# The first experts' slot list from bf16 one-hot products of coded token numbers, and a read-back in four pieces on two queues

## The chip, the core and the metric

One core of a Trainium2 chip runs the whole program in one launch. The metric is the device time of a launch in microseconds (us). TensorE (PE) multiplies matrices, VectorE (DVE) and ScalarE (ACT) work elementwise, GpSimd (POOL) issues the indirect transfers here, and SyncE (SP) issues the plain ones. SBUF is the memory on the core, PSUM the one that TensorE writes.

## The reference, cut to what matters

Two decoder layers of attention, a mixing step and experts, on x of 8 x 256 tokens of 256 numbers. The change is in the experts of the first layer (`L0_ffn`): each token takes the 4 best of 16 experts.

```python
def _L0_ffn_ref(x, router_w, expert_bias, gate_proj, up_proj, down_proj):
    logits = jnp.einsum('bsh,eh->bse', x, router_w) + expert_bias
    scores = jax.nn.softmax(logits, axis=-1)
    top_w, top_idx = jax.lax.top_k(scores, 4)
    top_w = top_w / jnp.sum(top_w, axis=-1, keepdims=True)
    g = jnp.einsum('bsh,khe->bske', x, gate_proj)
    u = jnp.einsum('bsh,khe->bske', x, up_proj)
    act = jax.nn.silu(g) * u
    out = jnp.einsum('bske,keh->bskh', act, down_proj)
    sel = jnp.take_along_axis(out, top_idx[..., None], axis=2)
    return jnp.sum(sel * top_w[..., None], axis=2)
...
x = x + _L0_ffn_ref(_layernorm(x, axis=-1), L0_ffn_router_w, ...)
```

## The kernel before

The program is a row of stages, each a block whose engines meet at a barrier at its end. `routed_experts` is the third stage of layer 0. With T = 2048 tokens, P = 128 partitions, NT = 16 token tiles (a tile is 128 tokens), E0 = 16 experts and TOPK0 = 4 choices, it sorts the 8192 (token, choice) pairs by expert into slots, an expert's slots rounded up to whole tiles of 128. TILES = 79 such slot tiles are always worked on; slots that no pair fills read and add a spare zero row.

- *Routing.* PE forms the logits, DVE takes the best 8 of 16 per token, and prefix sums by bf16 matmuls give each pair its slot number (`slot`).
- *Slot list* (lines 1181 to 1209). A slot number is split into its tile (`hi`) and its lane in the tile (`lo`). For each token tile i, DVE writes for each choice j a one-hot matrix of lanes (`lanes`, 128 columns) and a one-hot matrix of slot tiles multiplied by the token's number plus one (`tiles`, 79 columns), eight instructions in f32. PE multiplies them and sums all 64 products in one PSUM tile (line 1030): at lane l and slot tile e stands the token's number plus one, or 0. There are four buffers of each matrix; `tiles_made` tells PE that a pair is written, `placed` tells DVE that its buffer is free. Meanwhile DVE works out which expert owns each slot tile (`over`, `owner`, `ids`, `pick`), and then turns the PSUM tile into `index`, the row that each slot reads; empty slots get one of 128 spare rows.
- *Expert loop.* POOL waits for `index`, fetches the rows of a slot tile by an indirect transfer (`moe_xs`, six ahead), and adds the weighted result `moe_y` back by an indirect adding transfer to one of two sums in HBM (`acc[0]`, which starts as x, and `acc[1]`, which starts as zero), by turns. PE, ACT and DVE do the two projections between.
- *Read-back.* When all adds have landed, SP loads `acc[0]` into `k.x` and `acc[1]` into `rows`, sequence by sequence, 16 transfers of 256 KB (lines 971 to 974). DVE waits for all of them (`back`) and adds the two in 8 instructions (line 1239). A layer norm follows behind the barrier.

The order on every engine is the order in which the code is written; there is no scheduler. `Chain.link` makes the next DVE instruction wait for the one before.

## Time and profile before

| | us |
|---|---|
| median of 3 runs | 4484.63 |
| lowest, highest | 4478.69, 4495.13 |
| the profiled execution | 4505.4 |
| its span, first to last instruction | 4503.6 |

The profile is of one execution. A start in the timeline is microseconds from the first instruction. The stage of the change runs from about 849 to 1215 us. Of an engine's row, the bracket at the end gives its idle time just ahead and what ended it. A granted clock of 0.50 is 1.2 GHz on TensorE, 1.00 is 2.4 GHz.

### The profile page before, as it was taken

How to read it: one execution, taken by the hardware profiler on the slowest of the kernel's cores; microseconds unless marked ns; L12 is line 12 of the kernel's file. 1: busy time of each engine (PE TensorE's matmuls, PEld its weight loads, DVE VectorE, ACT ScalarE, POOL GpSimd, SP SyncE). 2: the span in 40 equal slices, each digit the busy share in tenths (PEclk: the TensorE clock that was granted, in tenths of full speed). 3: DMA queues.
4: the chain of work that ended last, by engine and by line, in shares of the span. 5: the costliest groups of instructions: out<-in, count | busy, mean ns of one | idle time of the engine just before them, and what ended most of it. 6: DMA issues, size and time to landing. Idle time of an engine off the chain costs nothing. (4 is left out here: it accounts for less than half of the span.)

```text
span 4503.6 us, 58245 instructions
## 1 busy us (share of the span) xinstructions
...
## 2 busy tenths in 40 slices
...
DMA packets 225351, 152.21 MB, mean 34 GB/s; under 512 B 125496, under 2 KB 211702, under 8 KB 224096
## 3 DMA queue, kind: packets, MB, share of 16 engines
...
q8 instruction: 100, 1.64, 0.1%
...
## 5 line engine op out<-in xcount | busy, mean ns | idle before, releaser
L1869 DVE SCALAR_TENSOR_TENSOR dl_y<-ps,dl_taps,dl_y 128x255 f32<-128x255 f32 (+2 forms) x1536 | 653.0, 475 | 130.6 <-ACT dl_y L1765 126.4
L1600 PE MATMUL ps<-xnT,dl_wkqv 128*128 128x256 f32 x2048 | 544.8, 392 | 29.0 <-DVE dl_lp L1912 23.3
L1600 PEld LDWEIGHTS ps<-xnT,dl_wkqv 128*128 128x128 f32 x2048 | 370.4, 194 | 81.2 <-issue 38.2
L366 POOL TENSOR_TENSOR at_rs<-at_ss,mhalf 128x15 f32<-128x15 f32 x32 | 125.5, 3921 | 745.8 <-DVE at_ss L553 745.8
L1523 POOL TENSOR_TENSOR dl_rn<-dl_n,mhalf 128x4 f32<-128x4 f32 x128 | 173.3, 1354 | 553.0 <-DVE dl_n L1885 553.0
L452 PE MATMUL ps<-at_shared,at_v 128*128 128x256 f32 (+2 forms) x1280 | 315.7, 380 | 4.6 <-ACT at_shared L676 0.2
L1765 ACT ACTIVATE dl_y<-ps,dl_taps 128x256 f32<-128x256 f32 x512 | 260.2, 560 | 106.2 <-PE ps L1600 106.2
L428 PE MATMUL ps<-at_kT,at_qT 128*128 128x320 f32 (+2 forms) x1024 | 271.2, 397 | 2.8 <-ACT at_kT L658 2.8
L1541 POOL TENSOR_TENSOR dl_inv_u<-dl_inv_u,dl_inv_tmp 64x30 f32<-64x30 f32 (+14 forms) x480 | 259.0, 540 | 37.6
L452 PEld LDWEIGHTS ps<-at_shared,at_v 128*128 128x128 f32 (+1 forms) x1280 | 211.1, 190 | 89.3 <-issue 64.0
L392 PE MATMUL ps<-at_wq,at_xb 128*128 (+1 forms) x512 | 246.1, 614 | 4.5 <-POOL at_xb L360 2.4
L442 PE MATMUL ps<-ident,at_probs 128*128 128x128 f32 (+1 forms) x1152 | 173.8, 283 | 96.3 <-DVE at_probs L587 93.1
L460 PE MATMUL ps<-at_wo,at_oT 128*128 (+1 forms) x1024 | 234.8, 382 | 18.7 <-ACT at_oT L681 18.7
L1625 PE MATMUL ps<-dl_wo,dl_z 128*128 128x256 f32 x1024 | 243.2, 380 | 0.0
L1538 POOL TENSOR_TENSOR dl_inv_tmp<-dl_inv_u,dl_inv_a 64x30 f32<-64x30 f32 (+14 forms) x480 | 232.9, 485 | 24.7
L358 POOL COPY at_xb<-xnT 128x512 f32 (+1 forms) x64 | 38.9, 609 | 566.5 <-PE ps L400 561.7
L1773 ACT ACTIVATE dl_z<-dl_y 128x512 f32<-128x512 f32 x256 | 161.5, 631 | 185.2 <-DVE dl_y L1869 185.2
L442 PEld LDWEIGHTS ps<-ident,at_probs 128*128 128x128 f32 (+1 forms) x1152 | 124.1, 135 | 169.5 <-DVE at_probs L587 156.3
L1611 PE MATMUL ps<-dl_z 128*128 128x512 f32 (+1 forms) x512 | 225.4, 523 | 0.0
L460 PEld LDWEIGHTS ps<-at_wo,at_oT 128*128 128x128 f32 x1024 | 189.4, 190 | 54.7 <-issue 27.5
L428 PEld LDWEIGHTS ps<-at_kT,at_qT 128*128 128x128 f32 x1024 | 175.1, 191 | 70.8 <-ACT at_kT L658 13.7
L570 DVE TENSOR_REDUCE at_mx<-ps 128x2 f32<-128x640 f32 x128 | 105.6, 825 | 180.6 <-PE ps L428 177.1
...
## 6 DMA issues: line engine op xcount, KB each, us to landing
dl_grow<-decay_rows SPq DMA_DIRECT2D x128, 128.0 KB, 3.0
...
delta_diag<-dl_lp SPq DMA_DIRECT2D x512, 8.0 KB, 1.5
dl_diag<-delta_diag_tt SPq DMA_DIRECT2D x512, 8.0 KB, 1.7
...
```

What stands on the lines that cost most here:

```text
L392: last = nc.tensor.matmul(k.ps[h][:, t, :], xb[h][:, c, t * P:(t + 1) * P], wq[:, c, ds(group(u) * (G * HD), G * HD)], start=c == 0, stop= ...
L428: last = nc.tensor.matmul(o[:, 0:nk], qT[h][:, r, t * P:(t + 1) * P], kT[h][:, 0:nk], start=True, stop=cross)
L442: last = nc.tensor.transpose(slot(h, (r % 2) * 4 + pieces[j])[0:w, t * P:(t + 1) * P], probs[h][:, (r % 2) * TB + t, j * P:j * P + w], k.i ...
L452: last = nc.tensor.matmul(slot(h, (r % 2) * 4 + 3)[:, c0:S], v[h][0:w, j, :], pT[h][0:w, r % 2, j, c0:S], start=j == 0, stop=j == KT - 1)
L460: last = nc.tensor.matmul(slot(h, t), oT[h][:, hh, t * P:(t + 1) * P], wo[:, ds(group(u) * G + hh, 1), :], start=hh == 0, stop=hh == G - 1)
L1538: nc.gpsimd.tensor_tensor(tmp, inv_u[:, 0:i, i:i + 1].to_broadcast([GP, i, w]), inv_a[:, i:i + 1, i + 1:Q32].to_broadcast([GP, i, w]), ALU ...
L1541: nc.gpsimd.tensor_tensor(inv_u[:, 0:i, i + 1:Q32], inv_u[:, 0:i, i + 1:Q32], tmp, ALU.subtract)\
L1600: last = nc.tensor.matmul(bank(h, m // 2, (m % 2) * S, (m % 2 + 1) * S), wkqv[h][:, c, m * P:(m + 1) * P], k.xnT[:, c, u.seq * S:(u.seq + ...
L1611: last = nc.tensor.matmul(bank(h, blk, 0, 2 * (S - blk * P)).rearrange("p (a s) -> p a s", a=2), z[h][:, 0, blk * P:(blk + 1) * P], z[h][: ...
L1625: last = nc.tensor.matmul(bank(h, 3, t * D, (t + 1) * D), z[h][:, 2 + m, t * P:(t + 1) * P], wo[h][:, m, :], start=m == 0, stop=m == 1)
L1765: last = nc.scalar.activation(y[h][:, m, :], bank(h, m // 2, (m % 2) * S, (m % 2 + 1) * S), ACT.Identity, bias=taps[h][:, m, KC:KC + 1], s ...
L1869: last = nc.vector.scalar_tensor_tensor(y[h][:, m, back:S], bank(h, m // 2, (m % 2) * S, (m % 2 + 1) * S - back), taps[h][:, m, KC - 1 - b ...
```

## The change

In the slot list, the one-hot matrices become bf16, and one DVE instruction writes the four choices of a token tile at once: `lanes` as a comparison over 4 x 128 columns, `tiles` as one over 4 x 79. Both compare a row of bf16 numbers 0 to 127 (`iotab`), repeated for each choice, with a value per choice, repeated along the columns (`lob`, `hib`). A token's number is coded as 2^i (1 + p / 128), i being its token tile and p its partition, which bf16 holds exactly. ACT multiplies the one-hot `tiles` by the code (`tile_codes`, 128 x 316, new semaphores `coded` and `codes_ready`), and PE multiplies `lanes` with `tile_codes`, now in bf16. Since the upper 16 bits of the f32 result are 128 (127 + i) + p, the token's number is read off them as an integer (`found_code`), less 127 x 128. The codes, `iotab` and `empty_at` are made by 18 DVE instructions at the stage's start, ahead of the wait for the router.

In the read-back, SP loads `acc[0]` in four transfers of 512 KB and ACT loads `acc[1]` in four of its own, each after all adds have landed; a semaphore per quarter lets DVE add quarter by quarter, in four instructions of 1024 columns.

```diff
@@ -23,6 +23,7 @@
 U32 = mybir.dt.uint32
+U16 = mybir.dt.uint16
 ALU = mybir.AluOpType
...
 AX_X = mybir.AxisListType.X

@@ -880,19 +881,21 @@
     MAGIC = 12582912.0
+    CODE = 127.0 * P
     RX, RH, RY, AHEAD = 8, 2, 4, 6
...
     summed, counted = k.sem("moe_summed"), k.sem("moe_counted")
-    tiles_made = k.sem("moe_tiles")
+    tiles_made, coded, codes_ready = k.sem("moe_tiles"), k.sem("moe_coded"), k.sem("moe_codes")
     placed, index_ready, ids_ready = k.sem("moe_placed"), k.sem("moe_index"), k.sem("moe_ids")
...
     y_ready, added = k.sem("moe_y_ready"), [k.lasting_sem(f"moe_added{q}") for q in range(2)]
-    back, joined = k.sem("moe_back"), k.sem("moe_joined")
+    PARTS, NP = 4, NT // 4
+    back, joined = [k.sem(f"moe_back{c}") for c in range(PARTS)], k.sem("moe_joined")
     xtab = nc.dram_tensor("expert_rows", (ROWS, W), F32, kind="Internal").ap()
...
     with ExitStack() as st:

@@ -915,11 +918,14 @@
         table = sb("table", [P, NT, E0])
-        slot, hi, lo = sb("slot", [P, NT, TOPK0]), sb("hi", [P, NT, TOPK0]), sb("lo", [P, NT, TOPK0])
-        ident_row = sb("ident_row", [P, NT])
-        lanes = [sb(f"lanes{i}", [P, TOPK0, P]) for i in range(4)]
-        tiles = [sb(f"tiles{i}", [P, TOPK0, TILES]) for i in range(4)]
-        pad_row = sb("pad_row", [P, TILES])
+        slot, hi = sb("slot", [P, NT, TOPK0]), sb("hi", [P, NT, TOPK0])
+        hib, lob = sb("hib", [P, NT, TOPK0], BF16), sb("lob", [P, NT, TOPK0], BF16)
+        iotab, code = sb("iotab", [P, P], BF16), sb("code", [P, NT])
+        lanes = [sb(f"lanes{i}", [P, TOPK0, P], BF16) for i in range(4)]
+        tiles = [sb(f"tiles{i}", [P, TOPK0, TILES], BF16) for i in range(4)]
+        tile_codes = [sb(f"tile_codes{i}", [P, TOPK0, TILES], BF16) for i in range(4)]
+        found, found_code = sb("found", [P, TILES]), sb("found_code", [P, TILES])
+        empty_at, empty = sb("empty_at", [P, 1]), sb("empty", [P, TILES])
         index = sb("index", [P, TILES], U32)
...
         owner = sb("owner", [P, TILES])

@@ -969,9 +975,9 @@
                     sp.wait_ge(added[q], 16 * ((TILES + 1 - q) // 2))
-                for b in range(B):
-                    for q, to in enumerate((k.x[:, TB * b:TB * b + TB, :], rows[:, TB * b:TB * b + TB, 0:D])):
-                        sp.dma_start(to, acc[q][S * b:S * b + S].rearrange("(t p) d -> p t d", p=P)).then_inc(back, 16)
+                for c in range(PARTS):
+                    sp.dma_start(k.x[:, NP * c:NP * c + NP, :],
+                                 acc[0][P * NP * c:P * NP * (c + 1)].rearrange("(t p) d -> p t d", p=P)).then_inc(back[c], 16)
 
...
             def _(pool):

@@ -1025,9 +1031,9 @@
                 for i in range(NT):
-                    pe.wait_ge(tiles_made, i + 1)
+                    pe.wait_ge(coded, i + 1)
                     for j in range(TOPK0):
-                        last = nc.tensor.matmul(k.ps[0][:, 1, 0:TILES], lanes[i % 4][:, j, :], tiles[i % 4][:, j, :],
+                        last = nc.tensor.matmul(k.ps[0][:, 1, 0:TILES], lanes[i % 4][:, j, :], tile_codes[i % 4][:, j, :],
                                                 start=i == 0 and j == 0, stop=i == NT - 1 and j == TOPK0 - 1)
...
 

@@ -1090,6 +1096,13 @@
                 nc.scalar.activation(ex[:, :, :], ex[:, :, :], ACT.Exp).then_inc(exps_done, 1)
+                act.wait_ge(codes_ready, 1)
+                for i in range(NT):
+                    act.wait_ge(tiles_made, i + 1)
+                    if i >= 4:
+                        act.wait_ge(placed, i - 3)
+                    nc.scalar.activation(tile_codes[i % 4][:, :, :], tiles[i % 4][:, :, :], ACT.Copy,
+                                         scale=code[:, i:i + 1]).then_inc(coded, 1)
 
...
                     act.wait_ge(up_ready, i + 1)

@@ -1117,12 +1130,22 @@
                         weigh(i - 2)
+                for q in range(2):
+                    act.wait_ge(added[q], 16 * ((TILES + 1 - q) // 2))
+                for c in range(PARTS):
+                    act.dma_start(rows[:, NP * c:NP * c + NP, 0:D],
+                                  acc[1][P * NP * c:P * NP * (c + 1)].rearrange("(t p) d -> p t d", p=P)).then_inc(back[c], 16)
 
...
                 dve.wait_ge(loaded, 96)
+                nc.vector.tensor_copy(iotab[:, :], iota[:, :])
+                nc.vector.tensor_scalar(empty_at[:, :], pidx[:, :], CODE + T, None, ALU.add)
+                for i in range(NT):
+                    last = nc.vector.tensor_scalar(code[:, i:i + 1], pidx[:, :], float(2 ** i) / P, float(2 ** i), ALU.mult, ALU.add)
+                last.then_inc(codes_ready, 1)
                 dve.wait_ge(routed, 1)
...
                                                 bias[:, :].unsqueeze(1).to_broadcast([P, NT, E0]), ALU.add))

@@ -1180,18 +1203,15 @@
                 ch.link(nc.vector.tensor_scalar(hi[:, :, :], hi[:, :, :], MAGIC, MAGIC, ALU.add, ALU.subtract))
-                ch.link(nc.vector.scalar_tensor_tensor(lo[:, :, :], hi[:, :, :], -float(P), slot[:, :, :], ALU.mult, ALU.add))
-                ch.link(nc.vector.tensor_scalar(ident_row[:, :], iota[:, 0:NT], float(P), pidx[:, 0:1], ALU.mult, ALU.add))
-                ch.link(nc.vector.tensor_scalar(ident_row[:, :], ident_row[:, :], 1.0, None, ALU.add))
+                nc.vector.tensor_copy(hib[:, :, :], hi[:, :, :])
+                ch.link(nc.vector.scalar_tensor_tensor(lob[:, :, :], hi[:, :, :], -float(P), slot[:, :, :], ALU.mult, ALU.add))
                 for i in range(NT):
...
                         dve.wait_ge(placed, i - 3)
-                    for j in range(TOPK0):
-                        nc.vector.tensor_scalar(lanes[i % 4][:, j, :], iota[:, :], lo[:, i, j:j + 1], None, ALU.is_equal)
-                    for j in range(TOPK0):
-                        last = nc.vector.tensor_scalar(tiles[i % 4][:, j, :], iota[:, 0:TILES], hi[:, i, j:j + 1],
-                                                       ident_row[:, i:i + 1], ALU.is_equal, ALU.mult)
-                    last.then_inc(tiles_made, 1)
+                    nc.vector.tensor_tensor(lanes[i % 4][:, :, :], iotab[:, :].unsqueeze(1).to_broadcast([P, TOPK0, P]),
+                                            lob[:, i, :].unsqueeze(2).to_broadcast([P, TOPK0, P]), ALU.is_equal)
+                    nc.vector.tensor_tensor(tiles[i % 4][:, :, :], iotab[:, 0:TILES].unsqueeze(1).to_broadcast([P, TOPK0, TILES]),
+                                            hib[:, i, :].unsqueeze(2).to_broadcast([P, TOPK0, TILES]), ALU.is_equal).then_inc(tiles_made, 1)
 
...
                                                 iota[:, 0:TILES].unsqueeze(2).to_broadcast([P, TILES, E0]), ALU.is_le))

@@ -1202,11 +1222,10 @@
                 dve.wait_ge(placed, NT)
-                ch.link(nc.vector.tensor_scalar(pad_row[:, :], k.ps[0][:, 1, 0:TILES], 0.0, T + 1.0, ALU.is_equal, ALU.mult))
-                nc.vector.tensor_scalar(owner[:, :], k.ps[0][:, 1, 0:TILES], 0.5, None, ALU.is_lt)
-                ch.link(nc.vector.tensor_tensor(pad_row[:, :], pad_row[:, :], k.ps[0][:, 1, 0:TILES], ALU.add))
-                ch.link(nc.vector.tensor_scalar(owner[:, :], owner[:, :], pidx[:, 0:1], -1.0, ALU.mult, ALU.add))
-                nc.vector.tensor_tensor(index[:, :], pad_row[:, :], owner[:, :], ALU.add).then_inc(index_ready, 1)
+                ch.link(nc.vector.tensor_copy(found[:, :], k.ps[0][:, 1, 0:TILES]))
+                ch.link(nc.vector.tensor_copy(found_code[:, :], found[:, :].bitcast(U16).rearrange("p (e t) -> p e t", t=2)[:, :, 1]))
+                ch.link(nc.vector.tensor_scalar(empty[:, :], found_code[:, :], 0.5, empty_at[:, 0:1], ALU.is_lt, ALU.mult))
+                nc.vector.scalar_tensor_tensor(index[:, :], found_code[:, :], -CODE, empty[:, :], ALU.add, ALU.add).then_inc(index_ready, 1)
 
...
                     dve.wait_ge(turned, i + 1)

@@ -1233,11 +1252,11 @@
                     gate(i)
-                dve.wait_ge(back, 32 * B)
-                for b in range(B):
-                    xt = k.x[:, TB * b:TB * b + TB, :]
-                    nc.vector.tensor_tensor(xt, xt, rows[:, TB * b:TB * b + TB, 0:D], ALU.add).then_inc(joined, 1)
-                dve.wait_ge(joined, B)
+                for c in range(PARTS):
+                    dve.wait_ge(back[c], 32)
+                    xt = k.x[:, NP * c:NP * c + NP, :]
+                    nc.vector.tensor_tensor(xt, xt, rows[:, NP * c:NP * c + NP, 0:D], ALU.add).then_inc(joined, 1)
+                dve.wait_ge(joined, PARTS)
 
```

What stands on DVE in the slot list, from the last step of the slot numbers on, before (the names are those above, the digit is the buffer):

```order
L1183 SCALAR_TENSOR_TENSOR moe_lo<-moe_hi,moe_slot 128x64 [waits moe_chain_m]
L1184 TENSOR_SCALAR moe_ident_row<-moe_iota,moe_pidx 128x16 [waits moe_chain_m]
L1185 TENSOR_SCALAR moe_ident_row<-moe_ident_row 128x16 [waits moe_chain_m]
L1190 TENSOR_SCALAR moe_lanes0<-moe_iota,moe_lo 128x128 [waits moe_chain_m]
L1190 TENSOR_SCALAR moe_lanes0<-moe_iota,moe_lo 128x128 x3
L1192 TENSOR_SCALAR moe_tiles0<-moe_iota,moe_hi,moe_ident_row 128x79 x4
L1190 TENSOR_SCALAR moe_lanes1<-moe_iota,moe_lo 128x128 x4
L1192 TENSOR_SCALAR moe_tiles1<-moe_iota,moe_hi,moe_ident_row 128x79 x4
L1190 TENSOR_SCALAR moe_lanes2<-moe_iota,moe_lo 128x128 x4
L1192 TENSOR_SCALAR moe_tiles2<-moe_iota,moe_hi,moe_ident_row 128x79 x4
L1190 TENSOR_SCALAR moe_lanes3<-moe_iota,moe_lo 128x128 x4
L1192 TENSOR_SCALAR moe_tiles3<-moe_iota,moe_hi,moe_ident_row 128x79 x4
```

And in the changed kernel:

```order
L1206 CAST moe_hib<-moe_hi 128x64 [waits moe_chain_m]
L1207 SCALAR_TENSOR_TENSOR moe_lob<-moe_hi,moe_slot 128x64
L1211 TENSOR_TENSOR moe_lanes0<-moe_iotab,moe_lob 128x512 [waits moe_chain_m]
L1213 TENSOR_TENSOR moe_tiles0<-moe_iotab,moe_hib 128x316
L1211 TENSOR_TENSOR moe_lanes1<-moe_iotab,moe_lob 128x512
L1213 TENSOR_TENSOR moe_tiles1<-moe_iotab,moe_hib 128x316
L1211 TENSOR_TENSOR moe_lanes2<-moe_iotab,moe_lob 128x512
L1213 TENSOR_TENSOR moe_tiles2<-moe_iotab,moe_hib 128x316
L1211 TENSOR_TENSOR moe_lanes3<-moe_iotab,moe_lob 128x512
L1213 TENSOR_TENSOR moe_tiles3<-moe_iotab,moe_hib 128x316
L1211 TENSOR_TENSOR moe_lanes0<-moe_iotab,moe_lob 128x512 [waits moe_placed_m]
L1213 TENSOR_TENSOR moe_tiles0<-moe_iotab,moe_hib 128x316
```

Eight instructions per token tile have become two, the wait on `placed` (`moe_placed_m`) stands ahead of `lanes` from the fifth token tile on, in both, and the two `ident_row` instructions are gone. On ACT, between the exponentials of the router and the expert loop, before:

```order
L1092 ACTIVATE moe_ex<-moe_ex 128x64 [waits moe_shifted_m]
L1098 ACT_TABLE_LOAD
L1098 ACTIVATE moe_sg0<-ps0 128x224 [waits moe_up_ready_m]
L1104 COPY moe_hT0<-ps1 112x256 [waits moe_h_turned_m]
L1098 ACTIVATE moe_sg1<-ps0 128x224 [waits moe_up_ready_m]
L1104 COPY moe_hT1<-ps1 112x256 [waits moe_h_turned_m]
L1098 ACTIVATE moe_sg0<-ps0 128x224 [waits moe_act_ready_m,moe_up_ready_m]
```

And in the changed kernel, the last five of the 16 copies and what follows:

```order
L1104 ACTIVATE moe_tile_codes3<-moe_tiles3,moe_code 128x316 [waits moe_placed_m,moe_tiles_m]
L1104 ACTIVATE moe_tile_codes0<-moe_tiles0,moe_code 128x316 [waits moe_placed_m,moe_tiles_m]
L1104 ACTIVATE moe_tile_codes1<-moe_tiles1,moe_code 128x316 [waits moe_placed_m,moe_tiles_m]
L1104 ACTIVATE moe_tile_codes2<-moe_tiles2,moe_code 128x316 [waits moe_placed_m,moe_tiles_m]
L1104 ACTIVATE moe_tile_codes3<-moe_tiles3,moe_code 128x316 [waits moe_placed_m,moe_tiles_m]
L1111 ACT_TABLE_LOAD
L1111 ACTIVATE moe_sg0<-ps0 128x224 [waits moe_up_ready_m]
L1117 COPY moe_hT0<-ps1 112x256 [waits moe_h_turned_m]
L1111 ACTIVATE moe_sg1<-ps0 128x224 [waits moe_up_ready_m]
```

Sixteen copies stand between the exponentials and the table load; from the fifth on they wait for `placed` as well. The table load, for the `sg` instructions, stood directly behind the exponentials. The read-back on SP before:

```order
L969 DMA expert_rows<-moe_rows 128x16x272 [waits moe_weighed_m]
L974 DMA x<-expert_sums0 128x2x256 [waits moe_added1,moe_added0]
L974 DMA moe_rows<-expert_sums1 128x2x256
L974 DMA x<-expert_sums0 128x2x256
L974 DMA moe_rows<-expert_sums1 128x2x256
L974 DMA x<-expert_sums0 128x2x256
```

In the changed kernel on SP, with the stage's last stores ahead:

```order
L972 DMA expert_sums1<-moe_zero 128x256
L973 DMA expert_rows<-moe_zero 128x272
L975 DMA expert_rows<-moe_rows 128x16x272 [waits moe_weighed_m]
L979 DMA x<-expert_sums0 128x4x256 [waits moe_added1,moe_added0]
L979 DMA x<-expert_sums0 128x4x256 x3
```

And on ACT, behind the last tiles of the expert loop:

```order
L1124 ACTIVATE moe_y0<-ps1,moe_wcol 128x256 [waits moe_added0,moe_taken_m,moe_down_ready_m]
L1117 COPY moe_hT0<-ps1 112x256 [waits moe_down_ready_m,moe_h_turned_m]
L1124 ACTIVATE moe_y1<-ps1,moe_wcol 128x256 [waits moe_added1,moe_taken_m,moe_down_ready_m]
L1124 ACTIVATE moe_y2<-ps1,moe_wcol 128x256 [waits moe_added0,moe_taken_m,moe_down_ready_m]
L1136 DMA moe_rows<-expert_sums1 128x4x256 [waits moe_added1,moe_added0]
L1136 DMA moe_rows<-expert_sums1 128x4x256 x3
```

Before there are sixteen of these transfers on SP. Half of the bytes have moved to ACT, and each queue waits for both sums.

## Rows read from the trace of the kernel before

**Rows 1.** The page of the profiled execution, its head.
```profile
span 4503.6 us, 58245 instructions
```

**Rows 2.** Timeline: start, duration, engine, line, operation, count, idle time before; slot list.
```profile
873.70 1.43 DVE L1140 TENSOR_TENSOR moe_eq<-moe_iota,moe_atf 128x256 f32<-128x256 f32 x4
...
881.74 0.37 SPq L969 DMA_DIRECT2D expert_rows<-moe_rows  x1
...
886.91 0.22 DVE L1183 SCALAR_TENSOR_TENSOR moe_lo<-moe_hi,moe_slot 128x64 f32<-128x64 f32 x1
...
887.65 0.88 DVE L1190 TENSOR_SCALAR moe_lanes<-moe_iota,moe_lo 128x128 f32<-128x128 f32 x4
...
889.36 0.87 DVE L1190 TENSOR_SCALAR moe_lanes<-moe_iota,moe_lo 128x128 f32<-128x128 f32 x4
...
889.50 27.60 PE L1030 MATMUL ps<-moe_tiles,moe_lanes 128*128 128x79 f32 x128 [10.72 <-DVE moe_tiles L1192]
...
914.91 1.48 DVE L1196 TENSOR_TENSOR moe_over<-moe_ends,moe_iota 128x1264 f32<-128x1264 f32 x1
...
919.78 0.24 DVE L1205 TENSOR_SCALAR moe_pad_row<-ps 128x79 f32<-128x79 f32 x1
...
921.93 1.24 POOL L987 DMA_INDIRECT moe_xs<-expert_rows,moe_index  x1 [71.33 <-DVE moe_index L1209]
```

**Rows 3.** Timeline of the read-back.
```profile
1193.76 0.37 SPq L974 DMA_DIRECT2D x<-expert_sums  x1
...
1202.12 0.89 SPq L974 DMA_DIRECT2D moe_rows<-expert_sums  x1
1209.07 4.91 DVE L1239 TENSOR_TENSOR x<-x,moe_rows 128x512 f32<-128x512 f32 x8 [26.47 <-DMA moe_rows<-expert_sums]
```

**Rows 4.** Busy time by stretch: length, PE, PEld, DVE, ACT, POOL, clock, DMA share, GB/s.
```profile
889.50:893.00 3.50, 3.50 (x17) 3.50 (x17) 3.50 (x18) 0.00 (x0) 0.00 (x0) 0.50 0.00 1
...
933.00:937.00 4.00, 3.40 (x8) 1.71 (x7) 0.81 (x4) 0.63 (x2) 0.00 (x0) 0.50 0.00 0
...
941.00:945.00 4.00, 4.00 (x18) 2.43 (x17) 0.91 (x4) 1.19 (x4) 2.71 (x2) 1.00 0.26 31
```

**Rows 5.** Groups by shape, read-back: count, busy us, mean ns, idle before.
```profile
L1239 DVE TENSOR_TENSOR x<-x,moe_rows 128x512 f32<-128x512 f32 x8 | 4.9, 684 | 26.5 <-DMA moe_rows<-expert_sums 26.5
```

**Rows 6.** Groups by shape, 847 to 921.5 us.
```profile
L1140 DVE TENSOR_TENSOR moe_eq<-moe_iota,moe_atf 128x256 f32<-128x256 f32 x4 | 1.4, 420 | 0.0
...
L1148 DVE TENSOR_TENSOR moe_scan<-moe_scan 128x256 bf16<-128x256 bf16 x4 | 1.2, 292 | 0.1
...
L1127 DVE TENSOR_TENSOR moe_lg<-ps,moe_bias 128x256 f32<-128x256 f32 x1 | 0.4, 425 | 23.2 <-PE ps L1015 23.2
```

**Rows 7.** Groups by shape, whole kernel, one row each of DVE, ACT and PE.
```profile
L2220 DVE TENSOR_TENSOR sp_mc<-sp_mc,sp_m 128x128 bf16<-128x128 bf16 x15 | 3.4, 226 | 0.5
...
L1779 ACT ACTIVATE dl_sq<-dl_z 128x512 f32<-128x512 f32 x128 | 81.0, 632 | 12.7 <-DVE dl_z L1879 12.7
...
L2183 PE MATMUL ps<-sp_m,sp_trib 128*128 128x128 bf16 x16 | 3.4, 312 | 19.9 <-DVEq L2221 19.9
```

**Rows 8.** DMA issues, 848 to 925 us: KB each, median us to landing.
```profile
expert_rows<-moe_rows SPq DMA_DIRECT2D x1, 2176.0 KB, 8.5
```

**Rows 9.** Timeline of the expert loop's start, TensorE and POOL.
```profile
930.86 3.35 PE L1054 MATMUL ps<-moe_wgu,moe_xT 128*128 x4 [0.60 <-DVE moe_xT L1215]
...
935.67 3.35 PE L1054 MATMUL ps<-moe_wgu,moe_xT 128*128 x4 [0.60 <-DVE moe_xT L1215]
...
941.92 1.64 POOL L996 DMA_INDIRECT expert_sums<-moe_y,moe_index  x1 [10.84 <-ACT moe_y L1111]
...
945.24 1.59 POOL L996 DMA_INDIRECT expert_sums<-moe_y,moe_index  x1 [0.31 <-issue]
```

**Rows 10.** Busy time by stretch, read-back; columns as in group 4.
```profile
1195.00:1203.00 8.00, 0.00 (x0) 0.00 (x0) 0.00 (x0) 0.00 (x0) 0.00 (x0) 0.50 0.96 302
1203.00:1207.00 4.00, 0.00 (x0) 0.00 (x0) 0.00 (x0) 0.00 (x0) 0.00 (x0) 0.50 1.09 371
```

## The prediction

> **What bounds the kernel now.** The profiled execution has a span of 4503.6 us [rows 1] and took 4505.4 us as timed; the three unprofiled runs have a median of 4484.6 us (4478.7 to 4495.1). I make the sum in microseconds of the trace and take it off the median, since 20 us lie between the two and the saving is a fixed number of microseconds. The stages of this program follow each other behind barriers, so what matters is which wait ends last inside the stage that the change touches. I read the timeline of the first experts' stage (about 847 to 1215 us), then the busy times by stretch, then the groups by shape, then the DMA rows.
>
> Three parts of that stage are in series. (1) The slot list: VectorE (DVE) writes one-hot matrices, TensorE multiplies them, 16 token tiles one after the other, from 887.65 to 914.91 us; then the tile owners and finally the index, on which GpSimd (POOL) had waited 71.33 us [rows 2]. (2) The expert loop of 79 tiles from 921.93 us, where POOL issues a fetch and an add per tile. (3) The read-back: first issue at 1193.76 us, the eight additions start at 1209.07 us, and nothing else runs [rows 3]. The change shortens (1) and (3) and leaves (2) alone.
>
> In (1) two engines are limits at once. DVE starts a token tile every 889.36 - 887.65 = 1.71 us, without a gap, and TensorE needs 27.60 us for its 128 passes (64 products, each of f32 being two passes), 1.73 us a tile [rows 2]; its row of busy time is full, 3.50 of 3.50 us, at half clock, 1.2 GHz [rows 4]. So neither a faster DVE nor a faster TensorE alone would give anything near the whole; the change makes both shorter.
>
> **The slot list, DVE.** Per token tile eight instructions become two: a comparison over 128x512 and one over 128x316. Two-input instructions of these sizes are in the trace in f32: the eight 128x512 additions take 4.91 us at 684 ns each [rows 3, 5], so a start every (4.91 - 0.68) / 7 = 0.604 us. Four 128x256 comparisons, of just this kind (a row repeated against one element repeated), take 1.43 us at 420 ns [rows 2, 6], so a start every 0.337 us. That is 1.04 ns per column, and 316 columns come to 0.400 us. One tile is 1.00 us if the bf16 comparison runs at the f32 rate.
> Does it? bf16 instructions with dense operands are faster here: 292 ns at 256 columns and 226 ns at 128 [rows 6, 7], 0.52 ns a column, which would give starts every 0.34 and 0.24 us, 0.59 us a tile. These two are my ends: 16 x 1.00 = 16.1 us, or 16 x 0.59 = 9.4 us, in place of 27.3 us. I take 1.00, because the row of the same form, 420 ns for 256 columns, is at one column per 1.04 ns, and the dense bf16 rows have no operand that repeats one element along the columns. Saved: 27.3 - 16.1 = **11.2 us**.
> The Trainium skill bears on this point: "Vector Engine (DVE) Microarchitecture Reference", section 5.1, says that a two-source instruction takes the packed two-per-cycle mode only if the innermost step of every operand is one, and that a 2-byte element read again and again was tried on trn2 and ran at 1x. By that rule the tile is 1.00 us; without it, with bf16 alone as the condition, 0.59 us. No row of the kernel before has such an operand in bf16.
>
> **Its links.** The product now needs a coded copy of the second matrix from ScalarE (ACT). A 128x512 ACT instruction from SBUF takes 632 ns [rows 7], so 128x316 takes less than that, under the 1.00 us of DVE; ACT is otherwise idle here. TensorE has 4 bf16 passes a tile; sixteen bf16 products of 128x128 keep it busy 3.4 us in all [rows 7], 0.21 us each, so at most 0.85 us a tile. Both stay under DVE's pace. DVE waits for `placed` of four tiles earlier, 4.0 us of room, against about 0.6 + 0.9 us for ACT and TensorE plus their signals. After the last tile the owners and `pick` take 919.78 - 914.91 = 4.87 us on DVE [rows 2]; they cover what ACT and TensorE still owe, before and now. If the cover were gone, at most 1.5 us would show.
>
> **Small edits.** In front of the loop three chained instructions of 64 or 16 columns go from 886.91 to 887.65 us [rows 2]; two replace them, the first unchained: 0.3 us saved. The index takes five instructions of some 0.24 us [rows 2]; now four: 0.2 us saved. The 18 new preparations (a cast of 128 columns, 17 of one column) stand ahead of the router's wait, where DVE was idle 23.2 us [rows 6]: nothing, even at 0.25 us each = 4.5 us after the constants have landed. ACT's table load for the expert loop moves behind its 16 copies; it has the 4.87 us plus the first fetch as cover, and costs nothing. Together with the 11.2 us the index is ready **11.7 us** earlier. Nothing else is then late: the token rows were issued at 881.74 us and landed 8.5 us later, at 890.2 [rows 2, 8], well before the new index at about 909 us.
>
> **The expert loop.** POOL waits 10.84 us for the first result, then adds every 945.24 - 941.92 = 3.3 us [rows 9]; the loop is its instruction issue and moves as a block. TensorE starts it at half clock: up-projections at 930.86 and 935.67 us, 4.8 us apart [rows 9], and full clock, 2.4 GHz, by 941 us [rows 4]. If that rise falls one tile earlier or later, the loop moves by 4.8 - 3.3 = 1.5 us either way; I put zero in the sum.
>
> **The read-back.** Before: 15.3 us from first issue to the start of the additions, then 4.9 us, 20.2 us in all [rows 3]. Two things change. First, the additions: they wait for a quarter at a time, so only the last (128x1024) follows the last transfer. From the 1.04 ns per column it is 0.684 + 512 x 0.00104 = 1.2 us; 3.7 us saved, provided the quarters land in order. Second, eight transfers of 512 KB on two queues instead of sixteen of 256 KB on one. The 4.2 MB flowed at 302 GB/s for 8 us, while SP was still issuing (its last at 1202.12 us), and at 371 GB/s after [rows 3, 10]. If all flows at 371 GB/s, it takes 11.3 us; with the same 1.2 us at the start and 1.0 us at the end, 13.6 us instead of 15.3. Ends: zero gain of transfer (3.7 us in all) and 371 GB/s throughout (3.7 + 1.7 = 5.4 us). Issue by ACT does not occur near here; if its start were 1 us slower than SP's, the sum is 4.4 us. I take **5.4 us**, as the faster rate begins where the issuing ends and four issues per queue are over in some 2 us.
> Here a rule of the skill speaks against the change: "DMA: Bandwidth & Descriptors", rules for kernel authors, says that spreading transfers over SP and ACT does not help bandwidth, since they share the same 16 engines. By it the second part is nothing and the saving is 3.7 us. The trace half agrees: the engines were busy 0.96 of the time even at 302 GB/s [rows 10].
>
> **Sum.** 11.7 + 5.4 = 17.1 us: 4484.6 - 17.1 = **4467.5 us**, 0.38% less. The profiled span would be about 4486.5 us. A measurement of this kernel can tell some 0.5% (22.4 us) from no change, so the likely result is "within 0.5%".
>
> **Rivals.**
> - *Packed comparisons.* bf16 at two columns a cycle in spite of the repeated element: another 16 x 0.41 = 6.6 us, so 4460.9 us, 0.53% less. For it the 292 ns rows, against it the form of the operand. Chance 0.12.
> - *The read-back gains only the additions.* Two queues share the engines; 3.7 instead of 5.4 us: 4469.2 us. Chance 0.25; it changes no sign.
> - *A slower chain in the slot list.* If ACT's copy and its signals held each tile at 1.7 us, part (1) would gain only 0.5 us, and the sum would be 4478.7 us. It needs ACT at nearly three times its row. Chance 0.04.
> - *The slow side: a cold TensorE.* The full matmul load of 887 to 917 us is now bf16 and less than half as long. Were it needed for the rise of the clock in the expert loop, every tile at half clock would cost 1.5 us over POOL's pace. From 12 extra such tiles on the saving is gone; at 30, 45 us are lost against 17.1 saved, 4512.5 us. Against it: the clock was still 0.50 after that full load, and rose only between 937 and 941 us, when the loop's own matmuls had run for four tiles [rows 4, 9]. Chance 0.02.
> - *The forecast* has the rest, 0.57, and with the read-back rival 0.82.
>
> **How the numbers follow.** Forecast and read-back rival lie at 4467 to 4469 us, 16 us under the median. The runs of before alone spread over 16 us, so the median of a few runs can be 6 us off, and a difference of two such medians more. That puts a sixth of their 0.82 beyond 0.5% faster (0.15) and leaves 0.66 within. Packed comparisons give 0.07 faster and 0.05 within; the slow chain 0.04 within; the cold TensorE 0.02 slower, and another 0.01 by the spread. Faster 0.22, same 0.75, slower 0.03. The range: 4460.9 - 6 = 4455 at the low end, and 4469.2 plus 1.5 (clock) plus 1 (ACT's issue) plus the spread, 4481, at the high one.
>
> **What would show it.** In the changed trace: the comparisons at about 684 and 480 ns and a start of `lanes` every 1.00 us (rival: 424 and 323 ns, 0.59 us); the index some 22 us after the first `lanes` of the stage, at about 909 us; TensorE with gaps between groups of four; the first fetch about 12 us earlier; an unchanged 272 us from first fetch to first read-back issue; the additions ending about 15 us after that issue, with 370 GB/s all through. It is wrong if ACT's copies wait for `placed`, if DVE shows idle time before `lanes`, if the quarters land together at the end, or if the granted clock of the loop's first 30 us is another.

## The result, and the profile after

| | before | changed |
|---|---|---|
| median of 22 runs each, us | 4487.2 (4475.4 to 4501.6) | 4477.8 (4460.8 to 4491.5) |
| ratio with 95% interval | | 0.9975 [0.9967, 0.9984] |
| profiled execution, us | 4505.4 (span 4503.6) | 4479.2 (span 4477.4) |
| first `lanes` to first fetch, trace | 34.3 | 22.8 |
| first fetch to first read-back issue | 271.8 | 269.9 |
| first read-back issue to end of the additions | 20.2 | 15.5 |

The change makes the kernel 0.25% faster (0.16 to 0.33%), about 11 us of 4487, against 17.1 forecast: within 0.5%, as forecast, and a real gain.

The timeline of the slot list after the change (start, duration, engine, line, operation, shapes, count, idle time before):

```profile
884.12 0.20 DVE L1206 CAST moe_hib<-moe_hi 128x64 bf16<-128x64 f32 x1
884.23 0.22 DVE L1207 SCALAR_TENSOR_TENSOR moe_lob<-moe_hi,moe_slot 128x64 bf16<-128x64 f32 x1
...
892.48 0.68 DVE L1211 TENSOR_TENSOR moe_lanes<-moe_iotab,moe_lob 128x512 bf16<-128x512 bf16 x1
892.59 0.56 ACT L1104 ACTIVATE moe_tile_codes<-moe_tiles,moe_code 128x316 bf16<-128x316 bf16 x1 [0.44 <-DVE moe_tiles L1213]
893.08 0.48 DVE L1213 TENSOR_TENSOR moe_tiles<-moe_iotab,moe_hib 128x316 bf16<-128x316 bf16 x1
...
893.21 0.45 PE L1036 MATMUL ps<-moe_tile_codes,moe_lanes 128*128 128x79 bf16 x4 [0.55 <-ACT moe_tile_codes L1104]
893.48 0.68 DVE L1211 TENSOR_TENSOR moe_lanes<-moe_iotab,moe_lob 128x512 bf16<-128x512 bf16 x1
...
900.48 1.47 DVE L1216 TENSOR_TENSOR moe_over<-moe_ends,moe_iota 128x1264 f32<-128x1264 f32 x1
...
901.17 1.28 ACT L1111 ACT_TABLE_LOAD   x1
...
905.34 0.24 DVE L1225 COPY moe_found<-ps 128x79 f32<-128x79 f32 x1
...
907.30 1.24 POOL L993 DMA_INDIRECT moe_xs<-expert_rows,moe_index  x1 [59.00 <-DVE moe_index L1228]
```

These rows answer to [rows 2]. `lanes` starts at 892.48 and again at 893.48: one token tile per 1.00 us, where it was 1.71. ACT and PE show idle time before each of their instructions (0.44 and 0.55 us), DVE none: DVE alone sets the pace now. POOL waited 59.00 us for the index instead of 71.33. The same stretch grouped by shape (count, busy us, mean ns, idle before), which answers to [rows 5, 6]:

```profile
L1211 DVE TENSOR_TENSOR moe_lanes<-moe_iotab,moe_lob 128x512 bf16<-128x512 bf16 x16 | 10.9, 682 | 0.0
L1104 ACT ACTIVATE moe_tile_codes<-moe_tiles,moe_code 128x316 bf16<-128x316 bf16 x16 | 8.9, 557 | 21.2 <-DVE moe_tiles L1213 21.2
L1213 DVE TENSOR_TENSOR moe_tiles<-moe_iotab,moe_hib 128x316 bf16<-128x316 bf16 x16 | 7.6, 477 | 0.0
```

682 ns in bf16 for 128x512 is the 684 ns of the f32 additions in [rows 5]: the narrower type bought nothing here.

The read-back, timeline, which answers to [rows 3]:

```profile
1177.20 2.60 SPq L979 DMA_DIRECT2D x<-expert_sums  x4
1177.20 2.69 ACTq L1136 DMA_DIRECT2D moe_rows<-expert_sums  x4
1182.78 1.23 DVE L1258 TENSOR_TENSOR x<-x,moe_rows 128x1024 f32<-128x1024 f32 x1 [16.71 <-DMA moe_rows<-expert_sums]
1186.24 1.23 DVE L1258 TENSOR_TENSOR x<-x,moe_rows 128x1024 f32<-128x1024 f32 x1 [2.24 <-DMA moe_rows<-expert_sums]
1189.17 1.23 DVE L1258 TENSOR_TENSOR x<-x,moe_rows 128x1024 f32<-128x1024 f32 x1 [1.71 <-DMA moe_rows<-expert_sums]
1191.51 1.23 DVE L1258 TENSOR_TENSOR x<-x,moe_rows 128x1024 f32<-128x1024 f32 x1 [1.12 <-DMA moe_rows<-expert_sums]
```

The quarters land in order, each addition is shorter than the wait ahead of it, and only the last, 1.23 us, follows the last landing. From issue to last landing it is 1191.51 - 1177.20 = 14.3 us (before 15.3, forecast 13.6); to the end of the additions 15.5 us. Seven other traces with this read-back have 14.6 to 14.8 us to the last landing, and four others with the old one 14.6 to 15.3, so the landing moved by about 0.4 us rather than 1.0: 14.67 in the mean of eight against 15.04 of five. The busy times by stretch (length, PE, PEld, DVE, ACT, POOL, clock, DMA share, GB/s) show why. After:

```profile
1177.20:1178.60 1.40, 0.00 (x0) 0.00 (x0) 0.00 (x0) 0.00 (x0) 0.00 (x0) 0.50 0.52 18
1178.60:1179.80 1.20, 0.00 (x0) 0.00 (x0) 0.00 (x0) 0.00 (x0) 0.00 (x0) 0.50 0.49 162
1179.80:1182.80 3.00, 0.00 (x0) 0.00 (x0) 0.03 (x1) 0.00 (x0) 0.00 (x0) 0.50 1.08 377
1182.80:1186.20 3.40, 0.00 (x0) 0.00 (x0) 1.20 (x1) 0.00 (x0) 0.00 (x0) 0.50 1.10 359
1186.20:1189.20 3.00, 0.00 (x0) 0.00 (x0) 1.25 (x2) 0.00 (x0) 0.00 (x0) 0.50 1.10 357
```

The same view before, for stretches that start as far behind the first issue:

```profile
1193.76:1195.20 1.44, 0.00 (x0) 0.00 (x0) 0.00 (x0) 0.00 (x0) 0.00 (x0) 0.50 0.11 30
1195.20:1196.40 1.20, 0.00 (x0) 0.00 (x0) 0.00 (x0) 0.00 (x0) 0.00 (x0) 0.50 1.01 339
```

In the second stretch, from 1.4 to 2.6 us behind the first issue, the one queue of before already moved 339 GB/s and the two queues of after 162. Other traces repeat it: 342 and 347 GB/s with the old read-back (before_again, slots_only), 80 and 96 with the new one (after_again, back_only). Afterwards the two hold about 358 GB/s from 5.6 us on, under the 371 of [rows 10].

The start of the expert loop, which answers to [rows 9]; timeline of PE:

```profile
911.85 3.35 PE L1060 MATMUL ps<-moe_wgu,moe_xT 128*128 x4 [0.61 <-DVE moe_xT L1234]
916.23 3.35 PE L1060 MATMUL ps<-moe_wgu,moe_xT 128*128 x4 [0.60 <-DVE moe_xT L1234]
920.87 1.77 PE L1060 MATMUL ps<-moe_wgu,moe_xT 128*128 x4 [0.60 <-DVE moe_xT L1234]
```

And the busy times by stretch, which answer to [rows 4] (the clock stands third from the end):

```profile
912.00:916.00 4.00, 3.63 (x6) 1.47 (x6) 0.34 (x1) 0.36 (x1) 3.09 (x4) 0.50 0.41 108
917.00:921.00 4.00, 3.40 (x9) 1.68 (x8) 0.69 (x2) 0.63 (x2) 0.00 (x0) 0.63 0.12 35
921.00:925.00 4.00, 4.00 (x16) 2.45 (x17) 1.09 (x7) 1.11 (x3) 0.00 (x0) 1.00 0.00 0
```

The clock is at 2.4 GHz by 921 us, 9 us behind the loop's first up-projection, with a lighter load of PE ahead of it than before. Two up-projections ran at half clock, 3.35 us each. In the first trace of before it was three (the third is the one at 935.67 in [rows 9]):

```profile
926.48 3.35 PE L1054 MATMUL ps<-moe_wgu,moe_xT 128*128 x4 [0.61 <-DVE moe_xT L1215]
...
940.40 1.67 PE L1054 MATMUL ps<-moe_wgu,moe_xT 128*128 x4
```

### The profile page after: what moved, and what is told of

It reads as the page before. It is cut to its first block and busy times, and to the rows that moved or that the text cites. A ratio compares the mean times of both kernels' runs of the same rounds, so it can differ in the third digit from the quotient of the medians.

```text
span 4477.4 us, 58055 instructions
## 1 busy us (share of the span) xinstructions
PE 3525.5 (79%) x17510; PEld 2721.9 (61%) x17510; DVE 2715.0 (61%) x7849; ACT 1622.4 (36%) x4134; POOL 1555.9 (35%) x2243
```

## The experiments

The theory was the prediction's: the change takes 11.7 us out of the slot list because DVE and TensorE both get faster, and 5.4 us (3.7 and 1.7) out of the read-back. The rivals: one part gives it all; only one engine was the limit; the gain exists in the trace but not in the time.

The stage times below are read from the traces the same way as the table at the top.

### One part at a time

**slots_only** is the changed kernel with the old read-back; **back_only** is the kernel before with the new one:

```diff
-                for c in range(PARTS):
-                    sp.dma_start(k.x[:, NP * c:NP * c + NP, :], ...
+                for b in range(B):
+                    for q, to in enumerate((k.x[:, TB * b:TB * b + TB, :], rows[:, TB * b:TB * b + TB, 0:D])):
...
```

> The changed slot list with the old read-back (sixteen transfers on SP, eight additions at the end). Theory A (the two parts save what the traces of the two kernels show, and the rest of the missing time is scatter of the later stages): 11.8 us from the slot list plus up to 1.9 us from the start of the expert loop, so 12 to 14 us less than before, ratio 0.9970; in the trace the time from the first lanes instruction to the first fetch is 22.8 us against 34.3. Rival B (the slot list's saving is partly paid back in later stages): 5 to 8 us less than before, ratio 0.9985, with the same 22.8 us in the trace.

Measured: ratio 0.9977 [0.9964, 0.9989], 5 to 16 us; from `lanes` to the fetch 22.8 us.

> The old slot list with the changed read-back (four transfers of 512 KB on SP and four on ACT, additions by quarters). Theory A: 4.7 us less than before, ratio 0.9990, 15.5 us from the first issue to the end of the last addition against 20.2. Rival B (the transfers on ACT's queue cost the following stages): 0 to 2 us less than before, the same 15.5 us in the trace. Together with the run of the slot list alone the two savings should add up to that of the whole change if A holds.

Measured: ratio 0.9986 [0.9975, 0.9997], 1 to 11 us; read-back 16.0 us (expected 15.5), `lanes` to the fetch 34.3 us. So each part is faster by itself, by 0.23% (10 us) and 0.14% (6 us). The intervals are too wide to tell either theory from its rival B, that later stages pay part of the saving back. The sum of the two, some 17 us, lies inside the interval that the whole gives in its second measurement:

> The changed kernel once more, word for word, on the chip of the other three, for a second trace. Theory A (scatter of the later stages): 22.8 us from the first lanes to the first fetch and 15.5 us for the read-back again, while the length of the following delta stage differs from that of the first trace by several us with the granted clock. Rival B (the change lengthens the delta stage): the delta stage, from the load of dl_wab to the load of the second at_wq, lasts again some 7 us longer than the 1739.5 us of the kernel before, whatever the clock.

Measured: ratio 0.9971 [0.9957, 0.9985], 13.0 us (6.7 to 19.3). Neither part gives it all.

On the rival of that run: the delta stage right behind the experts, from the load of `dl_wab` to that of the second `at_wq`, took 1741.5 us here, 1746.6 in the first trace of the changed kernel and 1739.5 in that of before. Over all fourteen traces it is 1732.9 to 1749.6 us; it is 1734.6 to 1735.7 where its granted clock is 0.98, and 1749.6 where it is 0.96. So the 7 us are not the change's. A smaller part is not ruled out: the four traces of kernels with both old parts have a mean of 1736.3 us, the ten others 1740.7.

### Which engine limited the slot list

**eight_coded** leaves DVE's eight instructions a tile as they were, but lets them write the coded bf16 matrix, so that TensorE's products are bf16 and ACT has nothing to do:

```diff
-                    nc.vector.tensor_tensor(lanes[i % 4][:, :, :], iotab...
-                    nc.vector.tensor_tensor(tiles[i % 4][:, :, :], iotab...
+                    for j in range(TOPK0):
+                        nc.vector.tensor_scalar(lanes[i % 4][:, j, :], iota[:, :], lo[:, i, j:j + 1], None, ALU.is_equal)
+                    for j in range(TOPK0):
+                        last = nc.vector.tensor_scalar(tile_codes[i % 4][:, j, :], iota[:, 0:TILES], hi[:, i, j:j + 1],
+                                                       code[:, i:i + 1], ALU.is_equal, ALU.mult)
+                    last.then_inc(tiles_made, 1)
```

**merged_f32** does the reverse: the two merged comparisons and ACT's codes, all in f32, so that TensorE keeps its 128 passes (with three buffers instead of four, and the codes written in place, for lack of room).

```diff
-        lanes = [sb(f"lanes{i}", [P, TOPK0, P], BF16) for i in range(4)]
-        tiles = [sb(f"tiles{i}", [P, TOPK0, TILES], BF16) for i in range(4)]
-        tile_codes = [sb(f"tile_codes{i}", [P, TOPK0, TILES], BF16) for i in range(4)]
+        lanes = [sb(f"lanes{i}", [P, TOPK0, P]) for i in range(3)]
+        tiles = [sb(f"tiles{i}", [P, TOPK0, TILES]) for i in range(3)]
+        tile_codes = tiles
```

> The changed kernel with its bf16 products, but DVE's eight instructions per token tile as before: lanes from the f32 row against an f32 scalar, and the coded tile in one instruction of two scalars, so that ACT does nothing here. Theory (two limits at once): DVE needs 1.71 us a tile as before, TensorE 0.5, and the time from the first lanes to the first fetch is 34.0 us, at most 0.5 less than before. Rival (TensorE was the limit, DVE only followed it): DVE's instructions run closer together and the time falls to 25 us or less.

> The changed kernel with all matrices of the slot list in f32 again: two merged comparisons per token tile and ACT's coding, but products of f32. For want of room there are three buffers, and ACT codes the tile in place. Theory (two engines were limits at once): TensorE needs 1.73 us a tile as before, so DVE, at 1.00 us a tile, waits for placed and the products end about 28 us after the first; the time from the first lanes to the first fetch is 34 to 36 us, nothing gained over the 34.3 of before. Rival (DVE alone was the limit): 22.8 us as in the change.

Timeline of eight_coded:

```profile
886.16 0.87 DVE L1205 TENSOR_SCALAR moe_lanes<-moe_iota,moe_lo 128x128 bf16<-128x128 f32 x4
...
886.30 0.45 PE L1036 MATMUL ps<-moe_tile_codes,moe_lanes 128*128 128x79 bf16 x4 [1.25 <-DVE moe_tile_codes L1207]
886.94 1.01 DVE L1207 TENSOR_SCALAR moe_tile_codes<-moe_iota,moe_hi,moe_code 128x79 bf16<-128x79 f32 x4
887.86 0.87 DVE L1205 TENSOR_SCALAR moe_lanes<-moe_iota,moe_lo 128x128 bf16<-128x128 f32 x4
```

Timeline of merged_f32:

```profile
888.68 0.69 DVE L1211 TENSOR_TENSOR moe_lanes<-moe_iotab,moe_lob 128x512 f32<-128x512 f32 x1
889.69 0.68 DVE L1211 TENSOR_TENSOR moe_lanes<-moe_iotab,moe_lob 128x512 f32<-128x512 f32 x1
...
890.48 27.59 PE L1036 MATMUL ps<-moe_tiles,moe_lanes 128*128 128x79 f32 x128 [10.30 <-ACT moe_tiles L1104]
...
894.21 0.69 DVE L1211 TENSOR_TENSOR moe_lanes<-moe_iotab,moe_lob 128x512 f32<-128x512 f32 x1 [0.62 <-PE ps L1036]
...
895.92 0.69 DVE L1211 TENSOR_TENSOR moe_lanes<-moe_iotab,moe_lob 128x512 f32<-128x512 f32 x1 [0.62 <-PE ps L1036]
```

With bf16 products alone DVE still starts a tile every 887.86 - 886.16 = 1.70 us, and PE now idles 1.25 us a tile; `lanes` to the fetch stays at 34.1 us. With merged f32 comparisons alone DVE waits 0.62 us a tile for PE, whose 27.59 us are unchanged; the pace is 895.92 - 894.21 = 1.71 us and the phase 32.1 us. That is under the 34 to 36 us expected: DVE runs up to three tiles ahead of PE, so it ends its last tile 25.3 us after its first start and not 27.3, and the tile owners follow from there; PE's last product, at 918.07 us, is done before DVE wants it at 918.86. The change needs both parts: either alone gives 0.2 or 2.1 us of the 11.5. (Each kernel was timed once, at 4477.0 and 4478.7 us, which says nothing at this size; both have the new read-back.) The first three comparisons of merged_f32 came every 1.00 us, 0.68 us each, until the buffers were full: f32 and bf16 cost DVE the same in this form.

### Would packed comparisons have been possible?

**choices_inner** stores the matrices with the choice innermost, so that no operand of the comparison repeats an element along its innermost dimension; PE then reads its operands with a step of four elements. The same values are computed.

```diff
-        lanes = [sb(f"lanes{i}", [P, TOPK0, P], BF16) for i in range(4)]
+        lanes = [sb(f"lanes{i}", [P, P, TOPK0], BF16) for i in range(4)]
-                    nc.vector.tensor_tensor(lanes[i % 4][:, :, :], iotab[:, :].unsqueeze(1).to_broadcast([P, TOPK0, P]),
-                                            lob[:, i, :].unsqueeze(2).to_broadcast([P, TOPK0, P]), ALU.is_equal)
+                    nc.vector.tensor_tensor(lanes[i % 4][:, :, :], iotab[:, :, :],
+                                            lob[:, i, :].unsqueeze(1).to_broadcast([P, P, TOPK0]), ALU.is_equal)
...
-                        last = nc.tensor.matmul(k.ps[0][:, 1, 0:TILES], lanes[i % 4][:, j, :], tile_codes[i % 4][:, j, :],
+                        last = nc.tensor.matmul(k.ps[0][:, 1, 0:TILES], lanes[i % 4][:, :, j], tile_codes[i % 4][:, :, j],
```

> The changed kernel with the four choices as the innermost dimension of lanes, tiles and tile_codes, so that no operand of the two comparisons repeats one element along its innermost dimension; everything else as in the change. Theory (the form of the operand, not bf16 as such, sets the rate): the comparisons over 512 and 316 columns fall from 682 and 477 ns to about 424 and 323 ns, a tile from 1.00 us to 0.6 us, where DVE and ACT (557 ns a copy) are about equal; 5.5 to 6.5 us less than the changed kernel. Rival (the comparison runs one column a cycle in bf16 whatever the operands): 682 and 477 ns as before, no change. A second rival: TensorE reads its columns at a step of four elements and becomes the limit; then its group of four products lasts over 0.6 us and DVE waits for it.

Measured: ratio 0.9946 [0.9929, 0.9963]. Groups by shape in its slot list:

```profile
L1104 ACT ACTIVATE moe_tile_codes<-moe_tiles,moe_code 128x316 bf16<-128x316 bf16 x16 | 8.9, 559 | 14.4 <-DVE moe_tiles L1213 14.2
L1036 PE MATMUL ps<-moe_tile_codes,moe_lanes 128*128 128x79 bf16 x58 | 6.9, 258 | 11.2 <-ACT moe_tile_codes L1104 9.9
L1211 DVE TENSOR_TENSOR moe_lanes<-moe_iotab,moe_lob 128x512 bf16<-128x512 bf16 x16 | 6.7, 417 | 0.0
L1213 DVE TENSOR_TENSOR moe_tiles<-moe_iotab,moe_hib 128x316 bf16<-128x316 bf16 x16 | 5.1, 316 | 0.0
```

417 instead of 682 ns: per column (417 - 316) / 196 = 0.52 ns, the rate of the dense bf16 rows in [rows 6, 7]. The tile falls to 0.57 us, where DVE meets ACT's 559 ns, and `lanes` to the fetch to 15.9 us, 6.9 less than in the changed kernel. Operation, types and columns are the same; with the innermost repetition gone, so is the rate of one column per 1.04 ns. By the Trainium skill, "Vector Engine (DVE) Microarchitecture Reference", section 5.1, a two-source instruction that re-reads one 2-byte element runs at 1x and one that re-reads a row at the packed rate; both halves agree with these rows (682 and 417 ns).

### Eight more times the same work

At 11 and 5 us of 4480 the separate terms are close to what a time can show. So four kernels repeat one part: the products of the slot list nine times over (the counts of the semaphores go on, each round starts the sum afresh), or the read-back nine times, each round behind the additions of the last. Each repetition of the read-back loads and adds the same data again.

```diff
-                for i in range(NT):
-                    if i >= 4:
-                        dve.wait_ge(placed, i - 3)
+                for r in range(9 * NT):
+                    i = r % NT
+                    if r >= 4:
+                        dve.wait_ge(placed, r - 3)
```

The counterpart in the read-back of the changed kernel (SP shown, ACT likewise):

```diff
-                for c in range(PARTS):
-                    sp.dma_start(k.x[:, NP * c:NP * c + NP, :],
+                for r in range(9):
+                    if r:
+                        sp.wait_ge(joined, PARTS * r)
+                    for c in range(PARTS):
+                        sp.dma_start(k.x[:, NP * c:NP * c + NP, :],
```

> The kernel before with the loop over the 16 token tiles of the slot list run nine times (the same matrices are written and the same sum is formed anew each time, so the result is unchanged). Theory A (the trace's times are the cost in every run): eight more loops at 27.3 to 27.6 us, so 218 to 221 us over the kernel before. Rival B (a loop costs less outside the trace of before, as part of the missing time): under 200 us more.

> The changed kernel with its slot list loop run nine times in the same way. Theory A: eight more loops at 16.0 us, 128 us over the changed kernel (median near 4477), so near 4605, and 91 us less than the run of before with nine loops, on top of the 13 us of the change itself. Rival B (the changed loop costs more in the mean than in its trace): over 140 us more than the changed kernel.

> The kernel before with the read-back (sixteen transfers, then eight additions) run nine times, each after the additions of the last; both sums are read anew, so the result is unchanged. Theory A: eight more rounds of 20.2 us, 162 us over the kernel before. Rival (the first round is dearer than the mean, since it follows the adds): 140 us or less.

> The changed kernel with its read-back run nine times in the same way. Theory A: eight more rounds of 15.5 us, 124 us over the changed kernel, 38 us less than the same of the kernel before. Rival (the rate at the start of the flow does not depend on the number of transfers): the additions alone are saved, 3.7 us a round, 132 us more than the changed kernel. In the trace, the first quarter of each round should land 5.6 to 6.1 us after its issue.

| | median, us | over its parent | each round, time | each round, trace |
|---|---|---|---|---|
| before, slots x9 | 4705.1 | 217.5 | 27.2 | 27.3 |
| changed, slots x9 | 4601.1 | 123.7 | 15.5 | 16.0 |
| before, read-back x9 | 4645.5 | 155.6 | 19.5 | 20.1 |
| changed, read-back x9 | 4606.5 | 129.1 | 16.1 | 15.9 |

(The parent is before at the median of the same series, 4487.6 or 4489.9, or the changed kernel at the median of its 34 runs, 4477.4, which belong to other series.) The traced microseconds appear in the time, within 0.7 us a round. The products of a slot list cost 11.7 us less by the time and 11.3 by the trace (forecast 11.2), a read-back 3.3 or 4.2 less (forecast 5.4, the rival 3.7). With four runs of each, a difference by the time is good to some 1.2 us a round: it rules out 5.4 and cannot tell 3.7 from 4.2. Likewise 129.1 us lie between the 124 and 132 of the last run's theory and rival.

The busy time of one stretch shows TensorE's clock; the kernel before, with nine slot lists:

```profile
884.00:1100.00 216.00, 216.00 (x1014) 216.00 (x1014) 216.00 (x1015) 0.00 (x0) 0.00 (x0) 0.50 0.00 1
```

The changed kernel with nine:

```profile
890.00:1030.00 140.00, 62.73 (x560) 37.23 (x560) 140.00 (x281) 78.00 (x140) 0.00 (x0) 0.50 0.01 2
```

PE was busy without a gap for 216 us and stayed at 1.2 GHz; there was no warm TensorE to lose.

The timeline of the changed kernel's repeated read-back, its first and second round:

```profile
1183.43 1.22 DVE L1265 TENSOR_TENSOR x<-x,moe_rows 128x1024 f32<-128x1024 f32 x1 [17.68 <-DMA moe_rows<-expert_sums]
...
1192.14 1.22 DVE L1265 TENSOR_TENSOR x<-x,moe_rows 128x1024 f32<-128x1024 f32 x1 [1.25 <-DMA moe_rows<-expert_sums]
1199.32 1.23 DVE L1265 TENSOR_TENSOR x<-x,moe_rows 128x1024 f32<-128x1024 f32 x1 [5.96 <-DMA moe_rows<-expert_sums]
```

A first quarter is there about 6 us behind the addition before it (5.6 to 6.2 in the eight rounds), the other three 3.3, 2.9 and 2.5 us apart. At 357 GB/s the 4.19 MB of a round take 11.7 us of the 16; nothing tried here shortened those.

### A version that is faster than both

**inner_own_sum** is choices_inner, with each queue waiting only for the adds into the sum that it reads:

```diff
-                for q in range(2):
-                    act.wait_ge(added[q], 16 * ((TILES + 1 - q) // 2))
+                act.wait_ge(added[1], 16 * (TILES // 2))
```

(and likewise SP for `added[0]`).

> The kernel with the choices innermost, and each queue waits only for the adds of the sum that it reads: ACT for those of acc[1], whose last add is issued some 2.3 us ahead of the last one to acc[0]. Theory: ACT's transfers start 2 to 2.4 us ahead of SP's, and the last addition ends 13.3 to 14 us after SP's first issue in place of 15.5; 1.5 to 2.2 us less than with the choices innermost alone, which no timing of this kernel can show, so the trace decides. Rival: the transfers of acc[1] share the engines with the last add and delay its landing, so that SP starts as much later as ACT starts earlier, no gain.

Measured: ratio 0.9948 [0.9933, 0.9964], against 0.9946 of choices_inner: the second step can't be told in the time. Its timeline:

```profile
1160.69 1.57 POOL L1001 DMA_INDIRECT expert_sums<-moe_y,moe_index  x1 [0.97 <-DMA expert_sums<-moe_y,moe_index]
1161.96 2.59 ACTq L1134 DMA_DIRECT2D moe_rows<-expert_sums  x4
1165.55 3.25 SPq L978 DMA_DIRECT2D x<-expert_sums  x4
1172.64 1.23 DVE L1256 TENSOR_TENSOR x<-x,moe_rows 128x1024 f32<-128x1024 f32 x1 [19.51 <-DMA x<-expert_sums]
...
1177.03 1.22 DVE L1256 TENSOR_TENSOR x<-x,moe_rows 128x1024 f32<-128x1024 f32 x1 [0.17 <-DMA x<-expert_sums]
```

ACT's half starts 3.6 us ahead of SP's, since it need not wait for POOL's last add. Expected were 2 to 2.4 us; the rest is the rival's delay, for SP now starts 4.9 us behind the issue of that last add, where it was 3.7 in the changed kernel and 3.9 in choices_inner. From that last add's issue to the end of the additions it takes 1178.25 - 1160.69 = 17.6 us; in the changed kernel (last add at 1173.46) 19.3, and in choices_inner 19.9. So 1.7 to 2.3 us in the trace.

### What the time of the whole says

Over the 34 runs of the changed kernel and the 47 of before whose clock is on record, the difference of means is 12.8 us, plus or minus 2.8 (12.3 with the 22 of the first series). The traces say some 16 (11.8, and 4.1 for the read-back in the mean of its traces). Part of the gap may be this: the runs of one kernel scatter (standard deviation 6.3 us) with the mean granted clock, 3.5 us for each 0.001. At equal clock the changed kernel is 10.6 +- 1.5 us ahead; but what it leaves out ran at 0.50, so taking T us of it away raises the mean clock by T x 0.40 / 4470 of itself, and the fit counts 31% of T as clock. Undone, 10.6 becomes 15.4 +- 2.2 us. It is a fit over runs, not an experiment, and it does not rule out that the stages behind lose a few microseconds; the nine-fold kernels are the experiment, and they price the two parts alone.

**before_again**, the kernel before traced once more, asks what in its first trace was its own:

> The kernel before once more, word for word, for a second trace of it. Theory A (the first trace of before was a long one in stages that the change doesn't touch): the time from the load of sp_gate to the first sp_xT copy is 222 to 224 us and not 234.3, the expert loop 268 to 271 us and not 271.9, the slot list 34.3 us and the read-back 20.2 us again. Rival: 234 us again, so that the change would have shortened that stage too.

Span 4479.6 us, against 4503.6 in the first trace. Its slot list (34.3 us) and read-back (20.2) repeat. A stage of the last layer, ahead of its experts' loop, that took 234.3 us in the first trace took 222.5 here and 221.9 to 224.6 in twelve other traces; the first experts' loop took 268.6 here and 268.4 to 272.1 in all. A difference of two spans says nothing on a change of this size.

## Why the prediction was right, and where its steps missed

- **Direction and class.** Forecast 4467.5 us, range 4455 to 4481, within 0.5% most likely. Measured 4477.8: inside the range, 10 us above the forecast. Of these, the read-back is about 1.3. The median of before moved the other way (4484.6 of three runs, 4487.2 of 22: from the later one the forecast would be 4470.1, 7.7 us too low). What is left, some 6 us, is the difference between 16 us in the traces and 9 to 13 in medians and means, on which the last part of the experiments has a fit but no proof. That the total came out inside the range is owed in part to the spread, which the range allowed for.
- **The slot list, DVE.** Forecast 1.00 us a tile, 11.2 us saved: 914.91 - 887.65 = 27.3 became 900.48 - 884.48 = 16.0, 11.3 saved. The choice between 1.00 and 0.59 by the form of the operand, not its type, held, and choices_inner shows the other end in this very place (0.57).
- **Both engines are limits.** Held: 0.2 and 2.1 us for one alone, 11.5 for both.
- **Links.** ACT 557 ns under its bound of 632; PE 0.45 us for a tile's four products, under the bound of 0.85; no wait for `placed` on DVE. The table load at 901.17 lies under the owners' work.
- **Small edits.** 0.36 us from cast to first `lanes` where 0.74 had been, and the index 0.2 us shorter: 0.6 against 0.5 forecast. The whole phase gave about 11.8 against 11.7.
- **The expert loop.** Forecast unchanged, +-1.5 us for a rise of the clock one tile earlier or later: 271.8 became 269.9. The mechanism was right, its spread too small. From the first fetch to the issue of POOL's last add, the loop takes 264.5 to 265.2 us in the seven traces with one up-projection at half clock, 266.2 to 267.0 in the five with two, and 268.3 and 268.4 in the two with three, whatever the kernel. The kernel before alone has three (first trace) and one (before_again), so this isn't the change's.
- **The read-back.** This is the term that was mis-sized. The additions gave 4.9 - 1.2 = 3.7 us, as forecast. The transfers gave 0.4 instead of 1.7 (1.0 in this pair of traces): the step that lets all bytes flow at 371 GB/s behind the same 1.2 us at the start failed twice, with 162 GB/s where one queue had 339, and 357 to 359 GB/s in the middle. In all 4.1 instead of 5.4 us (4.2 in the nine-fold traces), nearer to the rival of 3.7 than to the forecast, to which the prediction gave only 0.25. The bytes do flow faster than while SP was issuing its sixteen transfers (298 GB/s in the first trace, 335 in that of slots_only, against 357 to 377), and the slower start takes part of it back. Whether the second queue or the larger transfers bring this was not tried apart.
- **The slow side.** The clock rose in the changed kernel too (1.00 by 921 us), and nine slot lists at full PE load did not raise it. It rose one up-projection earlier than in the first trace of before, so the prediction's sign "the granted clock of the loop's first 30 us is another" came true without the theory being wrong. Its count of four tiles ahead of the rise was a misreading: three up-projections had run at half clock.
- **The profiled span.** Forecast 4486.5, measured 4477.4: before's profiled execution was 20 us over its median, 12 of them in one later stage, and the changed one's was at its median.

By the Trainium skill, "DMA: Bandwidth & Descriptors", rules for kernel authors, issuing from several engines gives no bandwidth, only issue time saved. With 357 GB/s in the middle against 371 on one queue, this agrees for the flow once it runs. What is gained is small: the last issue ended 9.3 us behind the first before and 2.7 us after, the last landing moved by 0.4 us.
